# A second cross-attention in plain f32 on row halves and column strips, with a new order around it

### Which function is being tuned?

```python
def _L1_xattn_ref(latents, context, cos, sin, ...):
    q = (lat @ Wq).reshape(b, n, HEADS, DHEAD).transpose(0, 2, 1, 3)
    k, v = jnp.split(ctx @ Wkv, 2, axis=-1)
    ...
    k = apply_rope(k, cos[None, None], sin[None, None])
    attn = jnp.einsum('bhnd,bhsd->bhns', q, k) * DHEAD ** (-0.5)
    attn = jax.nn.softmax(jnp.clip(attn, -11.0, 11.0), axis=-1)
    out = jnp.einsum('bhns,bhsd->bhnd', attn, v)
    return out.transpose(0, 2, 1, 3).reshape(b, n, INNER) @ Wo + bo
```

### Which lines change?

- Scores: keys and queries stay whole f32. The two heads of a pair lie on partitions 0 to 63 and 64 to 127, and `s1` computes both at once, 4 matmuls of 64 rows for each head, alternating. The splits on ScalarE and VectorE are gone, and the transfers into the stacked keys are half as many.
- Queries: `q1` makes four heads with two matmuls of 128 columns.
- Values: `o1` works on groups of four heads, 32 columns each, in two halves of the head.
- Sums: VectorE makes one addition of halves for each unit (`hsum`), and `os` adds the rest with matmuls of ones on four column strips. For the last two units `os` reads the probabilities themselves. GpSimd takes no part.
- Order: `s1` 0 comes ahead of the last `yy`; key projections 6 and 7 move from the expert steps into the first two groups of the attention; the last group and the output projection are interleaved anew, and the last part of a layer norm of batch 0, with the ternary weights, comes right after group 5.

The core of the diff follows. Removed lines of the order, ScalarE and TensorE that stand in the listing above are cut.

```diff
-RING1 = 6
+LATE = 6
+RING1 = 8
+GROUPS = B * G
...
+        kst = reg_k[:, :].rearrange("p (b a t) -> p b a t", b=B, a=PAIRS)
...
+        hsum = w1[:, :, :]
...
+        qp = v0[:, :, :, :].rearrange("p c h d -> p (c h d)")[:, 0:4 * S].rearrange("p (r a q) -> p r a q", r=2, a=2)
+        rot_late = w2[:, :, :, :].rearrange("p e f d -> p (e f d)").rearrange("p (r h w n) -> p r h w n", r=2, h=2, w=2)
...
-        kp_at = {1: 0, 2: 1, 4: 2, 6: 3, 9: 4, 10: 5, 11: 6, 12: 7}
+        kp_at = {1: 0, 2: 1, 4: 2, 6: 3, 9: 4, 10: 5}
...
+            if n == B * E - 4:
+                order += [("q1", 0), ("q1", 1)]
+        order += [("s1", 1), ("ln1", 1, 0), ("kp", LATE)]
+        for g in range(1, GROUPS):
+            order.append(("s1", 2 * g))
+            if g == 1:
+                order += [("ln1", 1, 1), ("kp", LATE + 1)]
+            elif g == 2:
                 order.append(("l1t", 1))
...
+            if g > 1 and g + 1 < GROUPS:
+                order.append(("q1", g + 1))
+            order.append(("o1", g - 1, 0))
+            if g == G + 1:
                 order.append(("w1o", 0))
...
+            if g == GROUPS - 1:
+                order += [("os", g - 1), ("rec", g - 1), ("s1", 2 * g + 1), ("o1", g - 1, 1), ("nrm", g - 1)]
+                continue
+            order.append(("s1", 2 * g + 1))
+            order.append(("o1", g - 1, 1))
+            if g == 1:
+                order += [("ln1", 1, 2), ("q1", 2)]
+            order += [("os", g - 1), ("rec", g - 1), ("nrm", g - 1)]
+            if g == G + 1:
+                order.append(("lnf", 0))
+        last = GROUPS - 1
+        order += [("w1p", 0, 0, 4), ("o1", last, 0), ("os", last), ("rec", last), ("o1", last, 1), ("w1p", 1, 0, 4), ("w1p", 0, 4, 6),
+                  ("w1p", 1, 4, 6), ("nrm", last), ("w1o", 1)]
...
-                elif kind == "s1":
-
-                    u = item[1]
-                    pool.wait_ge(clipped, u + 1)
-                    if u:
-                        pool.wait_ge(summed, u)
-                    p4 = prob[:, u % RING1, :].rearrange("p (k q) -> p k q", k=KT)
-                    link(nc.gpsimd.tensor_tensor(half_sums, p4[:, 0:2, :], p4[:, 2:4, :], ALU.add))
-                    if u >= 4:
-                        pool.wait_ge(pv1, (u - 4) // 2 + 1)
-                    nc.gpsimd.tensor_tensor(sums[:, u % 4, :], half_sums[:, 0, :], half_sums[:, 1, :],
-                                            ALU.add).then_inc(summed, 1)
...
                 elif kind == "q1":
+                    g = item[1]
+                    act.wait_ge(q1_ps, g + 1)
+                    if g >= 2:
+                        act.wait_ge(st_ps, UNITS + 4 * (g - 1))
+                    nc.scalar.activation(qp[:, g % 2, :, :], bank[7 if g == 1 else 6].rearrange("p (a q) -> p a q", a=2),
+                                         ACT.Copy).then_inc(q1_sb, 1)
+                elif kind == "s1":
                     n = item[1]
...
+                    if n == 0:
+                        act.wait_ge(rkey_sb, 2 * LATE)
+                    for u in (2 * n, 2 * n + 1):
+                        act.wait_ge(st_ps, UNITS + u + 1)
+                        if u >= RING1:
+                            act.wait_ge(pv1, (u - RING1) // 4 + 1)
+                            act.wait_ge(summed, u - RING1 + 1)
+                        nc.scalar.activation(prob[:, u % RING1, :], st2[u % 2][:, :], ACT.Exp,
+                                             scale=DK1 ** -0.5).then_inc(st_exp, 1)
...
-                elif kind == "ks":
-                    i = item[1]
-                    dve.wait_ge(kh_sb, i + 1)
-                    rounded, rest = key_parts(i)
-                    nc.vector.tensor_tensor(rest, rest, rounded, ALU.subtract).then_inc(kl_sb, 1)
-                elif kind == "q1":
-                    n = item[1]
-                    dve.wait_ge(qh_sb, n + 1)
-                    nc.vector.tensor_tensor(qq[n % 2][:, 1, :], bank[6], qq[n % 2][:, 0, :].bitcast(f32),
-                                            ALU.subtract).then_inc(ql_sb, 1)
...
                 elif kind == "s1":
-                    u = item[1]
-                    dve.wait_ge(st_exp, UNITS + u + 1)
-                    nc.vector.tensor_scalar(prob[:, u % RING1, :], prob[:, u % RING1, :], math.exp(-CLIP),
-                                            math.exp(CLIP), ALU.max, ALU.min).then_inc(clipped, 1)
-                elif kind == "o1":
                     n = item[1]
-                    dve.wait_ge(pv1, n + 1)
-                    link(nc.vector.reciprocal(rs1[:, n % 2, :], bank[4 + n % 2][:, S:2 * S]))
-                    nc.vector.tensor_tensor(oT1[:, n // PAIRS, n % PAIRS, :],
-                                            bank[4 + n % 2][:, 0:S], rs1[:, n % 2, :], ALU.mult).then_inc(o1_sb, 1)
-                    if n == 3:
+                    if n == 0:
+                        dve.wait_ge(h_ps, B * E * FT)
+                    for u in (2 * n, 2 * n + 1):
+                        dve.wait_ge(st_exp, UNITS + u + 1)
+                        nc.vector.tensor_scalar(prob[:, u % RING1, :], prob[:, u % RING1, :], math.exp(-CLIP),
+                                                math.exp(CLIP), ALU.max, ALU.min).then_inc(clipped, 1)
+                        dve.wait_ge(clipped, u + 1)
+                        if u >= UNITS - 2:
+                            continue
+                        if u >= RING1:
+                            dve.wait_ge(s1_ps, (u - RING1) // 4 + 1)
+                        nc.vector.tensor_tensor(hsum[:, u % RING1, :], prob[:, u % RING1, 0:2 * S],
+                                                prob[:, u % RING1, 2 * S:4 * S], ALU.add).then_inc(summed, 1)
+                elif kind == "rec":
+                    g = item[1]
+                    dve.wait_ge(s1_ps, g + 1)
+                    nc.vector.reciprocal(rs1[:, g % 2, :], bank[7][:, 0:S]).then_inc(rs_sb, 1)
+                elif kind == "nrm":
+                    g = item[1]
+                    dve.wait_ge(rs_sb, g + 1)
+                    dve.wait_ge(pv1, g + 1)
+                    nc.vector.tensor_tensor(oT1[:, g // G, 2 * (g % G):2 * (g % G) + 2, :],
+                                            bank[4 + g % 2].rearrange("p (a q) -> p a q", a=2),
+                                            rs1[:, g % 2, None, :].broadcast_to([P, 2, S]), ALU.mult).then_inc(o1_sb, 1)
...
+                    g = item[1]
+                    b = g // G
+                    if g % G == 0:
+                        pe.wait_ge(misc_done, misc[("l1t", b)])
+                    if g == 0:
+                        pe.wait_ge(in_wq, 16)
+                        pe.wait_ge(o0_sb, B * G + 1)
+                    if g < 2:
+                        pe.wait_ge(rot_m, LATE)
+                        pe.wait_ge(misc_done, misc_out)
+                    elif g == 2:
+                        pe.wait_ge(rot_m, B * G)
+                    else:
+                        pe.wait_ge(q1_sb, g)
+                    for i in range(2):
+                        w = (2 * (g % G) + i) * P
+                        last = mm(bank[7 if g == 1 else 6][:, i * S:(i + 1) * S], wq1[:, w:w + P], yT[:, b * S:(b + 1) * S])
+                    last.then_inc(q1_ps, 1)
+                elif kind == "s1":
                     n = item[1]
                     b, p = n // PAIRS, n % PAIRS
+                    pe.wait_ge(q1_sb, n // 2 + 1)
+                    if n == 0:
+                        pe.wait_ge(h_sb, B * E * FT)
+                    else:
+                        pe.wait_ge(st_exp, UNITS + 2 * n)
                     if p == 0:
...
                         for i in range(2):
...
+                            pe.wait_ge(kst_out[b][i], 16 * 8)
                     for k in range(KT):
                         for e in range(2):
...
+                            r = slice(e * DK1, (e + 1) * DK1)
+                            last = mm(st2[e][:, k * S:(k + 1) * S], kst[r, b, p, k * P:(k + 1) * P],
+                                      qp[r, n // 2 % 2, n % 2, :])
+                            if k == KT - 1:
+                                last.then_inc(st_ps, 1)
+                elif kind == "o1":
+                    _, g, half = item
+                    b = g // G
+                    if half == 0:
+                        pe.wait_ge(clipped, 4 * g + 4)
+                        if g >= 2:
+                            pe.wait_ge(o1_sb, g - 1)
+                        elif g == 0:
+                            pe.wait_ge(y_acc, B * E)
+                    for k in range(KT):
+                        for j in range(4):
+                            v = (4 * (g % G) + j) * DK1 + half * HALF
+                            last = mm(bank[4 + g % 2][HALF * j:HALF * (j + 1), half * S:(half + 1) * S],
+                                      v1[:, b * KT + k, v:v + HALF], prob[:, (4 * g + j) % RING1, k * S:(k + 1) * S],
```

(152 more changed lines are left out.)

71 lines of the change are left out of this document (8 added, 63 removed).

### What did one profiled run look like?

How to read it: one execution, slowest core, us unless ns; L and a number is a source line. 1 busy time by engine, 2 the same in 40 slices (tenths; PEclk the granted TensorE clock), 3 DMA queues, 4 the chain that set the end, 5 groups by cost and what they waited for, 6 DMA issues and landing times.

```text
span 294.7 us, 4750 instructions
## 1 busy us (share of the span) xinstructions
PE 253.1 (86%) x1772; PEld 169.1 (57%) x1772; DVE 203.6 (69%) x393; ACT 130.8 (44%) x196; POOL 121.0 (41%) x129
## 2 busy tenths in 40 slices
PE   0552899999999899989999999967899999999841
PEld 0232333334344488867888798645577778767530
DVE  0651099998853315776669443899999996899673
ACT  0225444666678654434543442835445351644000
POOL 2309200000000001513323530697799996699810
PEclk9996699999999999999999999999999999999995
DMA  5956572288222000037056000057780000000001
GB/s 146 226 138 142 152 146 68 57 294 228 83 64 73 2 2 0 0 89 183 18 126 161 0 2 0 1 120 161 160 201 5 2 3 0 2 0 0 3 0 36
DMA packets 16059, 22.79 MB, mean 77 GB/s; under 512 B 2700, under 2 KB 8708, under 8 KB 15748
## 3 DMA queue, kind: packets, MB, share of 16 engines
q1 hardware_dynamic: 11790, 16.15, 22.6%
q10 hardware_dynamic: 4246, 6.34, 7.4%
HBM read 12.45 MB, written 1.45 MB: 47 GB/s over the span
## 4 chain that ended last, share of the span: by engine, by line
PE 39%; POOL 30%; DVE 14%; issue 8%; DMA 4%; ACT 4%; POOLq 1%; SPq 0%; DVEq 0%; ACTq 0%
PE b L879 22%; POOL v L497 15%; PE st L879 14%; POOL ctxT L500 10%; DVE nmax L704 6%; DMA ctxT<-in_ctxT 4%; POOL reg_p L489 2%; POOL rstd L427 2%; ACT ctx_tok L548 1%; ACT reg_p L608 1%; PE b L976 1%; DVE st L641 1%; ACT reg_p L576 1%; DVE reg_p L816 1%; DVE y L652 1%
## 5 line engine op out<-in xcount | busy, mean ns | idle before, releaser
L497 POOL TENSOR_TENSOR v<-reg_p 128x512 f32<-128x512 f32 x32 | 45.2, 1411 | 18.8 <-DVE reg_p L841 15.2
L704 DVE TENSOR_REDUCE nmax<-b 128x1 f32<-128x512 f32 x64 | 41.3, 686 | 16.4 <-PE b L879 16.3
L879 PE MATMUL b<-reg_p,v 128*9 128x256 f32 (+1 forms) x512 | 49.0, 380 | 1.1 <-ACT reg_z L582 1.1
L623 ACT ACTIVATE reg_p<-st 128x1024 f32<-128x1024 f32 x32 | 31.6, 1025 | 37.6 <-PE st L879 34.8
L594 ACT ACTIVATE reg_z<-st,b 128x256 f32<-128x256 f32 x64 | 27.8, 474 | 30.3 <-PE st L879 30.3
L576 ACT ACTIVATE reg_p<-st 128x1024 f32<-128x1024 f32 x32 | 31.9, 1022 | 9.5 <-PE st L879 6.7
L879 PE MATMUL st<-qq,kst 128*128 128x256 f32 x256 | 34.7, 289 | 0.0
L879 PEld LDWEIGHTS st<-qq,kst 128*128 128x128 f32 x256 | 31.5, 190 | 5.4 <-issue 4.6
L879 PEld LDWEIGHTS b<-w,reg_z 128*128 128x128 f32 x256 | 30.9, 192 | 4.6 <-issue 3.8
L879 PEld LDWEIGHTS b<-reg_p,v 128*9 128x9 f32 (+1 forms) x512 | 22.7, 113 | 18.2 <-issue 5.4
L841 DVE TENSOR_SCALAR reg_p<-reg_p 128x1024 f32<-128x1024 f32 x32 | 31.9, 1028 | 1.1 <-ACT reg_p L623 1.1
(11 more groups left out here) (155 smaller groups left out, 318.4 us busy)
## 6 DMA issues: line engine op xcount, KB each, us to landing
kst<-reg_p SPq DMA_DIRECT2D x48, 128.0 KB, 2.3
reg_k<-k_scr SPq DMA_DIRECT2D x6, 384.0 KB
w<-in_w ACTq DMA_DIRECT2D x1, 2048.0 KB, 9.1
kst<-reg_q SPq DMA_DIRECT2D x16, 128.0 KB, 2.3
reg_q<-q_scr SPq DMA_DIRECT2D x6, 192.0 KB
k_scr<-reg_z SPq DMA_DIRECT2D x6, 128.0 KB
ctxT<-in_ctxT SPq DMA_DIRECT2D x2, 256.0 KB, 8.9
reg_p<-in_wv ACTq DMA_DIRECT2D x1, 512.0 KB, 11.1
```

Of the source, the lines that this page charges most:

```text
L497: link(nc.gpsimd.tensor_tensor(half_sums, p4[:, 0:2, :], p4[:, 2:4, :], ALU.add))
L623: nc.scalar.activation(prob[:, u % RING1, :], st2[u % 2][:, :], ACT.Exp, scale=DK1 ** -0.5).then_inc(st_exp, 1)
L704: nc.vector.tensor_reduce(nmax[:, q, i:i + 1], bank[4 + mx % 2], AX.X, ALU.max, negate=True).then_inc(mx_done, 1)
L879: return nc.tensor.matmul(o, l, r, start=start, stop=stop)
```

### How fast was the old version?

| what | us |
|---|---|
| device time, median of 2 runs (296.5 to 296.77) | 296.64 |
| the profiled execution: its own time, its span | 296.45, 294.7 |
| busy over the span: PE, DVE, ACT, POOL | 253.1, 203.6, 130.8, 121.0 |
| first scores matmul of the second attention starts | 182.55 |
| last addition of GpSimd for it starts | 276.96 |

### Did it help?

The edit saved 2.9% of the run time.

The changed kernel takes 289.71 us (median of 11 runs, 285.57 to 300.74) where the kernel before took 296.64. The ratio is 0.9705 with a 95% interval of 0.9658 to 0.9751. It leaves out the runs that are over 1.5% above the fastest of their kernel (four of these 11, two of the 10 before) and compares the means of the others, 287.9 and 296.65 us. So the change makes the kernel 2.5 to 3.4% faster. The profiled execution took 287.92 us, with a span of 286.2 against 294.7.

The account below looks back on a forecast made before the run. TensorE was taken to bound the second attention: eight groups fall from 93 to 82.5 us, 10 us less, and transfers and earlier scores give perhaps 2 us. Forecast 285 us, between 274 and 298.

Parts of the forecast that it names:

- the sum: Second attention, TensorE's instruction times added up: 93 us for eight groups before, 82.5 after, 10 us less.
- TensorE binds, and a group gets cheaper by 1.3 us: Second attention: TensorE sets the time; a group of four heads goes from 11.6 to 10.3 us.
- The sum before: Second attention, old kernel, one pair: scores 2.17, values 1.91, queries 1.08, sums 0.63; 5.8 us, 11.6 a group.
- The sum after: Second attention, changed kernel, one group: scores 3.8, values 4.4, sums 1.1, queries about 1.0; together 10.3 us.
- the values on strips: Second attention: 64 value instructions a group on strips of 32 columns, 0.069 us each, 4.4 us.
- The row halves overlap as column halves do: Scores of the second attention: 32 instructions a group at 0.119 us each, 3.8 us, if row halves overlap.
- The feared other side: Scores: row halves do not overlap, 30 us more, kernel about 315 us; slower had chance 0.12.
- VectorE does not take over: Second attention: VectorE loses subtractions and half of 28.0 us of reciprocals, gains 30 additions of 128x512, does not bind.
- The statement about the clip: VectorE's clip in the second attention: 1077 ns should fall with GpSimd silent; the first four took 686 ns.
- The two moved key projections only change place on TensorE.: Key projections moved from expert steps into the second attention: they only change place on TensorE.
- Perhaps 2 us: Halved key transfers and the earlier first scores: a gain of perhaps 2 us.
- the tail: The stretch after the last group of the second attention: stays about as long.

### Why was the prediction right on the whole and wrong on the opening?

The kernel before took 296.64 us, the changed one 289.71, by the ratio of 0.9705 about 287.9; 285 was forecast, with a range of 274 to 298. That the total came this near is in part luck: the sum left out a gain in the opening of the second attention and two losses, and they partly cancel.

**The main cause.** Two gains and two losses make the result, and each has its number. First, the second attention (32 heads, worked in 16 pairs) costs TensorE less: the ten pairs after the opening five went from 56.63 to 51.33 us, with TensorE busy 56.21 and 51.33 of them. With the two row halves run one after the other, instead of alternating, the same ten pairs took 61.16 us, 9.83 more, about ten times the 0.97 us that one pair's scores had grown by, so TensorE is what sets them. A group of four heads got 1.06 us shorter from start to start, and most of this comes from the queries (0.78), made with two matmuls of 128 columns instead of eight of 64, less from the scores on row halves (0.34). Second, GpSimd no longer adds up the probabilities, which had held the first five pairs: the old kernel without these additions (and so with three quarters of each softmax sum left out) went through them in 24.41 instead of 30.80 us, and took 288.49 us in all, close to what the whole change gives. Third, the changed kernel spends that second gain: its first five pairs take 31.98 us, because two key projections now stand there. With these two put back among the expert steps the five pairs took 24.16 us, and the time from the first expert matmul to the end fell from 180.02 to 176.86 us in the traces. In the time of the whole kernel the difference is not shown: the ratios to the kernel before, 0.9668 with the two put back and 0.9705 without, have intervals that overlap. Fourth, the expert steps start 2.69 us later, for a cause that stays open (below). The 7.81 us that the expert steps lost (78.99 to 71.18) are for the larger part that same work taken out: 3.4 us of projections and about 2 us of the last expert's second matmuls.

**TensorE binds, and a group gets cheaper by 1.3 us.** Forecast were 11.6 us for a group of four heads before and 10.3 after. The ten pairs are five groups and the output projection of batch 0: less its 3.6 us before (245.61 to 249.18 us) and 3.7 after (238.11 to 241.85), a group took 10.6 and 9.5 us. The sum before was 1 us high, because lengths of neighbouring groups of instructions overlap and were added up as if they didn't (for one pair 5.76 us of lengths stand in 5.28). The sum after was 0.8 high in one term, the values on strips: 4.4 us by the rate of the first attention's values, 3.6 measured from start to start. The difference, 1.1 us, was nearly right. The same step said that TensorE would bind at nearly the same pace without GpSimd's additions. This held in the ten pairs (56.63 us with them, 55.73 without) and failed in the first five, where they cost 6.39 us that the sum put at nothing.

**The row halves overlap as column halves do.** Forecast at 1.9 us for a pair, measured 1.93. The Trainium skill, page TensorEngine Tiling (Array Packing), section Tiling Modes, says that different tiles can load weights and multiply in parallel. The trace agrees: alternating, instructions of the two halves start 6 or 7 ns apart, and a pair takes 1.93 us against 2.90 in sequence. The feared other side, 30 us for matmuls that do not overlap, did not come. Its price was not measured: running one half after the other cost 15.5 us of span, but there the halves still overlap in part.

**VectorE does not take over.** Right in the ten pairs (39.98 of 51.33 us busy), wrong in the opening: from 184.6 to 206.1 us the chain that ended last runs almost wholly over VectorE. The statement about the clip held: its mean, 1028 ns over all 32 units before, fell to 753 with the moved projections in the attention and to 703 without. The four clips of 686 ns that it was read from are weak support, as GpSimd was not silent beside all of them: the one at 186.80 us took 0.68 us, and the addition that GpSimd started during it, at 186.94, took 1.13 instead of about 0.74.

**The step that failed: "The two moved key projections only change place on TensorE."** They were priced on TensorE alone, where 3.4 us move from one stretch to another. In the opening they brought eight products of about 0.6 us on VectorE and four additions of about 1.7 us on GpSimd into the one stretch where TensorE waits for VectorE: waits of 3.09 and 2.34 us, clips and additions of 1.64 to 1.76 us instead of 0.69 while GpSimd adds, and a granted clock of 0.68 behind the first wait. Put back, they cost the expert steps 4.73 us and give the opening 7.82. The first projection's own matmuls cost TensorE nearly nothing there, because they fill a wait of 2.09 us for ScalarE; the price is that of the second, which waits for VectorE and then runs at the lower clock. The Trainium skill, page SBUF — State Buffer, section Who interferes with whom, says that VectorE and GpSimd share one pair of ports under an exclusive lock. The trace agrees in that the same clip takes 1.75 us beside GpSimd's addition and 0.69 without.

**"Perhaps 2 us" for the rest, and the tail.** The tail went from 24.79 to 25.53 us, about as long, as forecast. What was not forecast is the part ahead of the expert steps, which the change does not touch: 103.49 us before, 106.18 after, and 108.94 and 108.83 in the two runs made from the changed kernel, 104.04 in the one made from the old. TensorE waits there for query parts on their way back from DRAM, as its timeline in the changed kernel shows (the time in brackets is the wait):

```profile
28.63 6.66 PE L851 MATMUL st<-reg_p,ctxT 128*128 128x512 f32 x8 [0.96 <-ACT ctxT L520]
37.30 0.59 PE L851 MATMUL b<-reg_k,reg_q 75*128 75x512 bf16 x2 [2.01 <-DMA reg_q<-q_scr]
```

The wait is 2.01 us here, 3.82 and 4.61 in the two runs made from the changed kernel, and none in the old. Three traces against two make it likely that this belongs to the changed program and not to chance; why the transfers land later was not tried and stays open. The later start, 2.7 us, and the 3.2 us of the moved projections are 5.9 us together, more than the 2.9 us by which the profiled execution (287.92 us) missed the forecast. The gain in the opening that the sum left out makes up for a part of them.

### What carries over to other kernels?

Work that is moved "off the bound engine's busy stretch" should be priced on every engine it uses, at the place where it lands; the opening of a pipeline, where the bound engine still waits for a helper, is a poor place for anything that the helper has to do. A chain of waits that runs through one engine does not say that this engine sets the pace: compare the busy time of the others in that stretch, and cut the stretch where the answer changes. Small contractions in plain f32 on alternating row halves can replace a split into two reduced-precision parts at no cost on TensorE: 1.93 us for the scores of a pair here, against 2.10 from start to start for the split form.

### What did the runs show of the hardware?

- The order of matmuls on row halves matters by itself: the same eight matmuls of 64 rows take 1.93 us when the halves alternate and 2.90 when one half follows the other. Each half runs at 0.21 to 0.22 us an instruction in either order; alternating, the two run side by side from the first instruction on, in sequence only where the second half starts before the first has ended.
- Freeing GpSimd sped up VectorE without touching it: the clip of 128x1024 took 1028 ns in the mean beside GpSimd's additions and 690 with them gone.
- One wait of 3.09 us on TensorE was followed by a granted clock of 0.68 and 0.69 over the next 5.4 us (0.50, the lower level, from 192.10 to 195.00), in which 32 value instructions took 2.71 us instead of 1.93.
